# Fourth heads of the queries and keys in one shared projection chunk, moved to their row tiles by small transfers

## The diff under test

The fourth heads of the four query tiles and of the four key tiles share one chunk ("both"): two query heads in each of its first two tiles, two key heads in each of its last two. The queries' second chunk is gone. From PSUM the shared chunk goes to its rows in two ways. For groups 0 and 1 ScalarE and VectorE copy 64 rows at a time, with a mask. For groups 2 to 7 ScalarE copies the chunk to SBUF together with the keys, and eight DMA transfers of nine rows each take the heads to their row tiles in `qt` and in a new tile `k4`. The loads of the gates are spread between these transfers. The query set of the weights has 272 columns in place of 400. In the lead-in GpSimd makes the left-over parts of group 1 before `rstd(2)` and all weight adds, and all four weight adds precede the parts of group 2; ScalarE does the later weight casts after `left_copy(1)`; VectorE does the sums of load 1 before the first masked keys.

```diff
-C_K, C_Q, C_V, C_P, C_F = 0, 256, 512, 512 + D, 512 + 2 * D
+C_K, C_B, C_Q, C_V, C_P, C_F = 0, 128, 256, 384, 384 + D, 384 + 2 * D
...
+            def fourth_heads(g):
+                p = g % RING
+                sp.wait_ge(k_copied, g - 1)
+                for i in range(2):
+                    for j in range(2):
+                        src, dst = TILE * j + HD * i, TILE * (2 * i + j) + HD * i
+                        sp.dma_start(qt[dst:dst + HD, p, 1, :], kt[src:src + HD, p, 1, :]).then_inc(fourth_in, 16)
+                        src += 2 * TILE
+                        sp.dma_start(k4[dst:dst + HD, p, :], kt[src:src + HD, p, 1, :]).then_inc(fourth_in, 16)
+
+            sp.wait_ge(fourth_set, 2)
+            fourth_heads(2)
             sp.wait_ge(gates_copied, 1)
             sp.dma_start(gate_d, gate_r[:, :]).then_inc(gate_out, 16)
...
+            gates_load(0, 0, 0, 4)
+            gates_load(1, 0, 4, B)
+            fourth_heads(3)
...
+            fourth_heads(4)
+            gates_load(2, 1, 0, B)
+            for g in range(5, GROUPS):
+                fourth_heads(g)
...
             rstd(0)
             rstd(1)
-            rstd(2)
-            weight_adds(0)
             pool.wait_ge(first_ready, 1)
             left_parts(1)
-            weight_adds(2 - 1)
-            weight_adds(2)
+            rstd(2)
+            for step in range(4):
+                weight_adds(step)
             left_parts(2)
-            weight_adds(3)
             pool.wait_ge(few_in, 16)
+            nc.gpsimd.memset(qt[:, 2, 1, :], 0.0).then_inc(fourth_set, 1)
+            nc.gpsimd.tensor_copy(k4[:, 2, :], few[:, 4 + PACK:5 + PACK].to_broadcast([P, GT])).then_inc(fourth_set, 1)
...
+            def both_copy(p, t, src, keys):
+                for i in range(2):
+                    half = slice(2 * TILE * i, 2 * TILE * (i + 1))
+                    mm = nc.scalar.activation(qt[half, p, 1, t], src[0:2 * TILE], ACT.Copy,
+                                              scale=few[0:2 * TILE, 2 + PACK + i:3 + PACK + i])
+                    if keys:
+                        mm = nc.scalar.activation(k4[half, p, t], src[2 * TILE:4 * TILE], ACT.Copy)
+                return mm
...
-                nc.scalar.activation(qt[:, g % RING, :, :].rearrange("p h t -> p (h t)"), bank(6 if g == 1 else 5), ACT.Copy)\
-                    .then_inc(q_copied, 1)
+                nc.scalar.activation(qt[:, g % RING, 0, :], bank(6 if g == 1 else 5)[:, 0:GT], ACT.Copy).then_inc(q_copied, 1)
...
             left_rows_copy(0, bank(0)[0:B])
             act.wait_ge(mod_ready, 4)
+            act.wait_ge(few_in, 16)
             modulate(0, bank(1))
...
-            for step in range(3):
-                weight_casts(step)
-            first_copies(1, bank(3)[:, 0:N], bank(3)[:, N:3 * N])
+            weight_casts(0)
+            weight_casts(1)
+            first_copies(1, bank(3)[:, 0:N], bank(3)[:, N:2 * N])
             left_rows_copy(1, bank(0)[0:B, P:P + 2 * LEFT])
             modulate(1, bank(1))
             left_copy(1)
+            weight_casts(2)
             weight_casts(3)
...
+            def keys_first(n, t, src):
+                dve.wait_ge((b0_done, b_done)[n], 1)
+                for i in range(2):
+                    half = slice(2 * TILE * i, 2 * TILE * (i + 1))
+                    ins = nc.vector.tensor_copy(k4[half, n, t], src[2 * TILE:4 * TILE])
+                ins.then_inc(fourth_keys, 1)
+
+            sums(1)
+            keys_first(0, tok(0), bank(6)[:, 0:N])
             dve.wait_ge(few_in, 16)
             mask_first(0, bank(5))
...
             add_maxima(1)
+            keys_first(1, slice(0, GT), bank(4)[:, 0:GT])
...
+                if b // GB >= 2:
+                    dve.wait_ge(fourth_in, 8 * 16 * (b // GB - 1))
...
-            first_chunks(0, C_K, (bank(5)[:, 0:N], bank(6)[:, 0:N]), k0_done)
+            first_chunk(0, C_B, bank(6)[:, 0:N], b0_done)
+            first_chunk(0, C_K, bank(5)[:, 0:N], k0_done)
             pe.wait_ge(wqv_in, 16)
-            first_chunks(0, C_Q, (bank(7)[:, 0:N], bank(7)[:, N:2 * N]), q0_done)
+            first_chunk(0, C_Q, bank(7)[:, 0:N], q0_done)
...
+                    if b // GB == 1:
+                        pe.wait_ge(both_copied, 1)
+                        pe.wait_ge(fourth_keys, 2)
+                    else:
+                        pe.wait_ge(fourth_in, 8 * 16 * (b // GB - 1))
                     pe.wait_ge(q_copied, b // GB)
...
-                    two_chunks(g, C_K, (bank(5)[:, 0:GT], bank(5)[:, GT:2 * GT]), k_done)
+                    chunk(g, C_K, bank(5)[:, 0:GT], k_done)
+                    chunk(g, C_B, bank(5)[:, GT:2 * GT], b_done)
...
-                    two_chunks(g, C_Q, (bank(5)[:, 0:GT], bank(5)[:, GT:2 * GT]), q_done)
+                    chunk(g, C_Q, bank(5)[:, 0:GT], q_done)
```

More of the change, by code:

```diff
@@ L84, in build @@
         warm = sb("warm", [P, P], BF16)
-        few = sb("few", [P, 2 + PACK])
+        few = sb("few", [P, 2 + PACK + 3])
         wm = sb("wm", [P, WCOLS])
@@ L130, in build @@
         kt = sb("kt", [P, RING, 2, GT])
+        k4 = sb("k4", [P, RING, GT])
         km = sb("km", [P, RING, PACK, GT])
@@ L163, in build @@
         stat_step, mv_ready, ve_ready, rs_ready = sem("stat_step"), sem("mv_ready"), sem("ve_ready"), sem("rs_ready")
-        hlf_ready, k0_done, q0_done, km0_ready, kt0_copied, q0_copied, km1_ready = (sem(n) for n in (
-            "hlf_ready", "k0_done", "q0_done", "km0_ready", "kt0_copied", "q0_copied", "km1_ready"))
+        hlf_ready, b0_done, k0_done, q0_done, km0_ready, both0_copied, q0_copied, km1_ready = (sem(n) for n in (
+            "hlf_ready", "b0_done", "k0_done", "q0_done", "km0_ready", "both0_copied", "q0_copied", "km1_ready"))
         xn_ready, left_step, left_ready, xt_done, ht_ready, hl_ready = (sem(n) for n in (
             "xn_ready", "left_step", "left_ready", "xt_done", "ht_ready", "hl_ready"))
-        k_done, k_copied, km_ready, q_done, q_copied, v_done, v_copied = (sem(n) for n in (
-            "k_done", "k_copied", "km_ready", "q_done", "q_copied", "v_done", "v_copied"))
+        k_done, b_done, k_copied, both_copied, km_ready, q_done, q_copied, v_done, v_copied = (sem(n) for n in (
+            "k_done", "b_done", "k_copied", "both_copied", "km_ready", "q_done", "q_copied", "v_done", "v_copied"))
+        fourth_in, fourth_set, fourth_keys = sem("fourth_in"), sem("fourth_set"), sem("fourth_keys")
         p1_done, max_ready, nmt_done, qa_ready = sem("p1_done"), sem("max_ready"), sem("nmt_done"), sem("qa_ready")
@@ L253, in _, with gates_load @@
             sp.wait_ge(gate_out, 16)
-            for i, (f, lo, hi) in enumerate(((0, 0, 4), (0, 4, B), (1, 0, B))):
+            def gates_load(i, f, lo, hi):
                 src = gate_d[lo:hi, f * D:(f + 1) * D]
@@ L331, in mask_keys @@
                 p = g % RING
-                pool.wait_ge(k_copied, g)
+                pool.wait_ge(k_copied, g - 1)
                 nc.gpsimd.tensor_tensor(km[:, p, :, :], kt[:, p, 0:1, :].to_broadcast([P, PACK, GT]),
-                                        few[:, 2:, None].to_broadcast([P, PACK, GT]), ALU.mult).then_inc(km_ready, 1)
+                                        few[:, 2:2 + PACK, None].to_broadcast([P, PACK, GT]), ALU.mult).then_inc(km_ready, 1)
             def alt_parts(n):
@@ L466, in result_copy @@
                 nc.scalar.activation(ot[:, b % 2, :], bank(4)[:, 0:2 * N], ACT.Copy).then_inc(ot_copied, 1)
+            def both_copy(p, t, src, keys):
[6 more added lines that the diff above has]
+                return mm
             def keys_copy(g):
-                act.wait_ge(k_done, g)
+                act.wait_ge(b_done, g)
                 if g == 1:
-                    nc.scalar.activation(kt[:, g % RING, 1, :], bank(4)[:, 0:GT], ACT.Copy).then_inc(k_copied, 1)
+                    both_copy(g % RING, slice(0, GT), bank(4)[:, 0:GT], False).then_inc(both_copied, 1)
                 else:
@@ L485, in attended_copy, with first_copies @@
                     .then_inc(att_copied, 1)
-            def first_copies(b, keys, queries):
-                act.wait_ge((k0_done, q0_done)[b], b + 1)
-                nc.scalar.activation(kt[:, 0, 1, tok(b)], keys, ACT.Copy).then_inc(kt0_copied, 1)
+            def first_copies(b, both, queries):
+                act.wait_ge((b0_done, q0_done)[b], b + 1)
+                both_copy(0, tok(b), both, b == 1).then_inc(both0_copied, 1)
                 act.wait_ge(q0_done, b + 1)
-                nc.scalar.activation(qt[:, 0, :, tok(b)], queries.rearrange("p (h t) -> p h t", h=2), ACT.Copy)\
-                    .then_inc(q0_copied, 1)
+                nc.scalar.activation(qt[:, 0, 0, tok(b)], queries, ACT.Copy).then_inc(q0_copied, 1)
             left_rows_copy(0, bank(0)[0:B])
             act.wait_ge(mod_ready, 4)
+            act.wait_ge(few_in, 16)
             modulate(0, bank(1))
-            first_copies(0, bank(6)[:, 0:N], bank(7)[:, 0:2 * N])
```

(74 more changed lines are left out.)

## What the kernel has to compute

```python
def _attn(x, w_qkv, b_qkv, w_proj, b_proj):
    qkv = (x @ w_qkv + b_qkv).reshape(b, n, 3, H, HD)      # H = 16, HD = 9
    q, k, v = (qkv[:, :, i].transpose(0, 2, 1, 3) for i in range(3))
    attn = softmax(einsum('bhnd,bhmd->bhnm', q, k) * HD ** -0.5)
    out = einsum('bhnm,bhmd->bhnd', attn, v).transpose(0, 2, 1, 3).reshape(b, n, d)
    return out @ w_proj + b_proj

ada = silu(t_emb) @ w_ada + b_ada                           # shift, scale, gate, twice
x = x + gate_a * _attn(modulate(_ln(x), shift_a, scale_a), ...)
h = modulate(_ln(x), shift_f, scale_f)
h = gelu(h @ w_fc1 + b_fc1) @ w_fc2 + b_fc2
return x + gate_f * h
```

## Where the time went without the edit

| | |
|---|---|
| time, median of 3 | 163.68 us (163.64 to 164.51) |
| profiled execution | 163.36 us, span 161.6 us |
| TensorE busy | 150.8 us (93%) |
| VectorE busy | 95.5 us (59%) |
| ScalarE busy | 92.8 us (57%) |
| GpSimd busy | 82.8 us (51%) |
| DMA | 7.89 MB, mean 49 GB/s |
| chain that ended last | TensorE 72%, GpSimd 14%, ScalarE 6%, VectorE 3% |

### Profiler output for the unedited kernel

One profiled execution on the slowest core, in us unless ns is written; L12 is line 12 of the kernel. 1 busy time (PEld: TensorE's weight loads), 2 busy tenths in 40 slices (PEclk: granted clock), 3 DMA queues, 4 the chain that ended last, 5 costly groups with the idle time before them and its releaser, 6 DMA issues.

```text
span 161.6 us, 5072 instructions
## 1 busy us (share of the span) xinstructions
PE 150.8 (93%) x1970; PEld 120.4 (75%) x1970; DVE 95.5 (59%) x277; ACT 92.8 (57%) x208; POOL 82.8 (51%) x235
## 2 busy tenths in 40 slices
PE   7988899999979999999999998876999999999993
PEld 2676586788757778887877876765798789888882
DVE  6578985867867757868867867732433524331003
ACT  3157947587769486477558556564835524643340
POOL 7119812805855970851961954623775675662110
PEclk9999999999999999999999999999999999999999
DMA  3893620299100000000000000000001011101111
GB/s 90 219 253 83 207 66 4 65 280 311 27 0 4 4 0 4 0 4 0 4 6 0 4 0 4 2 4 0 4 0 37 0 39 41 37 0 41 37 39 37
DMA packets 10921, 7.89 MB, mean 49 GB/s; under 512 B 785, under 2 KB 10226, under 8 KB 10898
## 3 DMA queue, kind: packets, MB, share of 16 engines
q1 hardware_dynamic: 10898, 7.57, 17.2%
HBM read 6.37 MB, written 1.20 MB: 47 GB/s over the span
## 4 chain that ended last, share of the span: by engine, by line
PE 72%; POOL 14%; ACT 6%; DVE 3%; issue 3%; POOLq 0%; DVEq 0%; ACTq 0%
PE upper L1087 12%; PE lower L813 8%; PE upper L822 7%; PE upper L793 7%; PE lower L1042 6%; PE upper L803 6%; PE upper L1042 4%; PE upper L759 3%; ACT ex L461 2%; PE lower L850 2%; POOL km L333 2%; PE lower L839 2%; PE lower L785 2%; PE lower L1043 2%; PE upper L806 2%
## 5 line engine op out<-in xcount | busy, mean ns | idle before, releaser
L461 ACT ACTIVATE ex<-lower 128x1024 f32<-128x1024 f32 x32 | 31.0, 1022 | 21.9 <-PE lower L813 21.9
L636 DVE TENSOR_REDUCE nm<-upper 128x4 f32<-128x512 f32 x32 | 20.6, 685 | 8.8 <-PE upper L806 8.8
L1087 PE MATMUL upper<-w,hg 128*128 128x144 f32 (+2 forms) x160 | 21.0, 285 | 0.0
L547 ACT ACTIVATE hg<-lower 128x256 f32<-128x256 f32 (+1 forms) x24 | 9.1, 383 | 20.3 <-PE lower L1043 20.1
L1087 PEld LDWEIGHTS upper<-w,hg 128*128 128x128 f32 (+2 forms) x160 | 20.1, 189 | 0.8
L642 DVE TENSOR_REDUCE nm<-upper 128x8 f32<-128x1024 f32 x16 | 19.4, 1214 | 0.0
L793 PE MATMUL upper<-ht,wm 128*128 128x256 f32 x56 | 17.4, 404 | 0.6 <-DVE nm L636 0.4
L822 PE MATMUL upper<-ex,vp 128*32 128x128 f32 x512 | 17.3, 275 | 0.5 <-DVE vp L663 0.5
L333 POOL TENSOR_TENSOR km<-kt,few 128x768 f32<-128x768 f32 x6 | 8.8, 1471 | 16.0 <-ACT kt L473 16.0
L813 PE MATMUL lower<-qa,km 32*128 32x128 f32 x384 | 14.6, 279 | 1.1 <-ACT hl L455 1.0
L803 PE MATMUL upper<-km,qt 32*128 32x384 f32 x128 | 14.8, 532 | 0.3 <-ACT qt L492 0.2
(11 more groups left out here) (155 smaller groups left out, 335.6 us busy)
## 6 DMA issues: line engine op xcount, KB each, us to landing
gates<-gate_d SPq DMA_DIRECT2D x1, 1152.0 KB, 10.8
out_x<-yo SPq DMA_DIRECT2D x7, 144.0 KB, 1.9
gates<-gate_d SPq DMA_DIRECT2D x1, 864.0 KB, 8.0
xs<-in_x SPq DMA_DIRECT2D x4, 144.0 KB, 3.5
xs<-in_x SPq DMA_DIRECT2D x2, 288.0 KB, 5.8
bl<-left_d SPq DMA_DIRECT2D x1, 512.0 KB, 5.3
wa<-in_w_ada SPq DMA_DIRECT2D x1, 360.0 KB, 5.4
wm<-in_w_main SPq DMA_DIRECT2D x1, 288.0 KB, 5.7
```

The lines of the kernel that those rows point to most:

```text
L461: nc.scalar.activation(ex[:, b % 2, 2 * i:2 * i + 2, :], lower[:, 2 * i:2 * i + 2, :], ACT.Exp, scale=SCALE).then_inc(ex_ready, 1)
L547: nc.scalar.activation(hg[0:m, g % 2, c, :], bank(2 + c % 4)[0:m, 0:GT], ACT.Gelu_apprx_tanh)\
L636: nc.vector.tensor_reduce(nm[:, r, TILE * j + MROW:TILE * j + MROW + 4], bank(4 + j).rearrange("p (h m) -> p h m", h=4), AX.X, ALU.max, ne ...
L1087: mm = nc.tensor.matmul(bank(6 + b)[:, 0:D], hg[0:n, g % 2, c, b * N:(b + 1) * N], w2[0:n, c, :], start=(c == 0), stop=(c == NCH - 1))
```

## Forecast, written ahead of the run

The prediction took TensorE to bound the attention body, GpSimd the lead-in and the path in units of groups 6, 7 and likely 3. It summed 163.68 - 1.2 (query chunk) - 0.9 (lead-in) to about 161.6 us, range 160.2 to 163.3.

## Measured

The kernel now needs 0.85% more time.

The changed kernel takes 165.26 us (median of 20 runs) against 163.67 us before (20 runs): a ratio of 1.0085, 95% interval 1.0065 to 1.0104. It is slower by 0.85%, and the time lies outside the predicted range. (The ratio leaves out executions in which the clock was disturbed.) The profiled execution took 164.37 us, with a span of 162.6 us against 161.6.

What follows compares the result with a forecast made beforehand.

Steps and rivals of the forecast that it cites:

- the price of an issue: Transfer queue, each group: an issue takes 0.32 us, so eight transfers are out in 2.6 us of some 6 us.
- Landing: After a group's transfers are issued: landing takes an estimated 2 us, leaving over 1 us before the scores.
- The rival it named: Transfer queue: 0.7 us an issue, six groups about 1.3 us late, near 169 us; slower by over 0.5% had chance 0.10.
- The dropped query chunk: Group 1 and the units making the queries of groups 2, 4 and 5: about 0.3 us each, 1.2 us gained.
- the units of groups 3, 6 and 7: Attention phase: the path through GpSimd from keys' copy to transpose stays (group 3 only likely), so nothing is credited.
- The lead-in: Start of the kernel, bound by GpSimd: new order and fewer weight columns bring group 1's scores about 0.9 us forward.
- The sum: Whole kernel: 163.68 - 1.2 - 0.9, about 161.6 us.

## Review

### Why the prediction was wrong

**The main cause.** The change loses because the eight small transfers of each group leave one queue one after the other. Each takes 0.70 us to issue, 0.74 us from one to the next. In group 5 the eighth leaves 5.9 us after the first, and the scores that wait for it start 1.2 us later, 7.2 us after the keys' copy. TensorE is ready for them 6.2 us after that copy and waits 1.0 us. Over five groups TensorE waits 3.2 us in the first trace and 3.8 us in a second. With the same transfers sent to a spare tile that no scores wait for (so that the fourth heads of groups 2 to 7 are left out), the kernel took 162.11 us against 164.91 us for the changed kernel on the same chip; with four transfers a group, still waited for (the other four heads left out), 162.03 us; with nine, 170.22 us. The kernel before took 163.43 us there.

**The step that failed: the price of an issue.** The prediction took 0.32 us for each issue, from a store of 16 narrow rows to memory, and so had eight out in 2.6 us with over 1 us to spare. They took 5.9 us. Landing, put at 2 us, was 1.2. Taken together 4.6 us were forecast and 7.2 measured. The trace before had no transfer of the same kind (SBUF to SBUF, rows of 1 KB), and the prediction used the cheapest kind of issue in it; the single loads at its start held the same queue for 0.40 to 0.66 us each. This step alone put the time outside the range of 160.2 to 163.3 us: without the waits it was 162.11 us. Why an issue within SBUF is dearer than that store stays open; with sixteen rows in place of nine it was still 0.59 us.

The Trainium skill ("DMA: Bandwidth & Descriptors", section "Issuing engines are not separate DMA queues") says that the time a sequencer needs to initiate a DMA "is usually small relative to the DMA itself". The trace does not agree for such small transfers: 0.70 us to issue against 1.2 us from the last issue to the scores; the measurement decides.

**The rival it named.** The prediction's strongest way to the other side was that each transfer costs 0.7 us of queue, so that each of six groups is about 1.3 us late. That was the right mechanism at the right price, and the group 5 wait of 1.0 us is near the 1.3 us it gave. Its time, 169 us, was too high. The waits were 0.3 to 1.3 us and in five groups, not six; the unit behind a wait is about 0.2 us shorter (5.53 against 5.73 us for unit 6), which would fit other engines catching up during the wait but was not tested; and the gains stood against it. What was wrong was the low chance it was given, 0.10 for slower by over 0.5%.

**The dropped query chunk.** 1.2 us were credited, 0.3 us each for group 1 and for units 1, 5 and 7. With the chunk put back where no transfer is waited for, the kernel took 163.03 us against 162.11, which is 0.8 us by the ratios to the kernel before. The reason given for crediting only part of the chunk's 0.59 us, that the result copy comes next behind TensorE, fits unit 7, where the transposes now start right at that copy's end. The share of the units was off: 0.47 us in unit 1, 0.19 in unit 7, and 0.04 each in unit 5 and for group 1. That the units of groups 3, 6 and 7 would gain nothing, because their path runs through GpSimd, was right: with and without the chunk they differ by 0.02 us at most.

**The lead-in.** 0.9 us were credited. The scores of batch 2 started 1.19 us earlier, so the new order does what was forecast. But unit 0 gave back 0.5 us (6.90 us against 6.39), so 0.7 us were left at the scores of batch 3. VectorE's half-height copies of 0.87 us stand ahead of the next row maxima and on the chain that ended last, which is the likely reason; no run took them out alone.

**The sum.** Without the waits the change gains 1.3 us (162.11 against 163.43), where 2.1 were forecast. The waits cost 2.8 us. The result is 1.5 us slower by the medians on one chip (164.91 against 163.43); by the ratios the three are 1.5, 2.7 and 1.2 us.

### What to carry to other kernels

Count small transfers by the time that the issuing queue needs for each, not by their bytes. The window is from the data's being ready to its first use, and what must fit is the number of transfers times the issue plus one landing. Take the price from a transfer of the same kind (source, target, row size), and where the trace has none, work the sum through with a dearer one as well. At the 0.66 us of the dearest single load at the start of the trace before, and with the prediction's own 2 us of landing, eight take an estimated 7.3 us, more than the 6 us there were. If the sum does not fit, cut the number of issues on the queue: four instead of eight removed the whole wait. Sharing them out over other queues was not tried.

### What the runs showed of the hardware that was not expected

A transfer of nine rows of 1 KB (9 KB) within SBUF held the queue for 0.70 us. In the same trace a load of 1152 KB held it for 0.48 us:

```profile
58.18 0.48 SPq L274 DMA_DIRECT2D gates<-gate_d  x1
```

With sixteen rows the issue was mostly 0.59 us, so a larger transfer can be cheaper to issue. One issue in the second trace of the changed kernel took 1.37 us, and the scores behind it waited 1.33 us.

With nine transfers a group the granted clock fell to the lower of its two levels (0.50, 1.2 of 2.4 GHz) for about 3 us, directly behind a wait of TensorE of 1.22 us, and that unit took 7.07 us instead of 5.47. Its first-score products of three heads took 1.33 us there and 0.93 us at full clock. So a wait can be followed by a loss of clock, but need not be: waits of 1.62, 1.74 and 1.64 us in the same trace were longer, and the clock behind them stayed at 1.00. What set this one apart was not settled.
